# Attention over chunks' means in three widths (8, 16 and 32 means by block), with a rearranged first stage

## The chip, the cores and the metric

The kernel runs on one core of one Trainium2 chip. The metric is the device time of one execution in microseconds (us), the median of several runs. "The own time" of the profiled execution is the time of the one run that was profiled; its span is the time from its first to its last instruction.

## What is computed

The reference is a block of three layers over x, 4096 tokens of 256 values:

```python
x = x + 0.5 * ffn(layernorm(x))        # 16 experts and a shared one
x = x + attention(layernorm(x))
x = x + 0.5 * ffn(layernorm(x))        # same weights again
```

Only the attention matters here. The input is one sequence of 4096 tokens, so there are C = 32 chunks of T = 128 tokens, with H = 16 heads of 16 values:

```python
s_intra = einsum('bhctd,bhcsd->bhcts', q, k) * scale
intra   = einsum(softmax(s_intra), v)                  # inside each chunk of 128 tokens
k_means, v_means = k.mean(axis=3), v.mean(axis=3)      # one mean key and value for each chunk and head
s_inter = einsum('bhctd,bhjd->bhctj', q, k_means) * scale
s_inter = where(chunk c >= chunk j, s_inter, -inf)     # chunk c sees the means 0..c
inter   = einsum(softmax(s_inter), v_means)
out     = (intra + inter) @ wo.T + bo
```

All of it is in float32, where needed by splitting a value into a high and a low part (float32r) and adding three products.

## The kernel before

The three layers are three programs that stand one behind the other, with a barrier between them. The change touches only the middle one, the function `attention`. There is no scheduler: every engine has an order that is written out by hand, and semaphores between them.

**Blocks and chunks.** The 4096 tokens are 8 blocks (`NB`) of 512, each of 4 chunks (`TPB`) of 128. In what follows b is a block, n = 4b + j a chunk.

**Work of a block**, done ahead of the chunks that need it. `x_turn(b, c)` on TensorE transposes the normalised x (`at_xn`) into a PSUM bank (two instructions' worth, c = 0 and 1), `x_high` on ScalarE and `x_low` on VectorE make the two parts of it (`at_xt_part`) and the sums over each chunk. `project(b, k, g)` makes queries (k = 0) and keys (k = 1), two halves g each; ScalarE (`queries`, `keys_high`) and VectorE (`queries_low`, `keys_low`) split them. SyncE stores the parts to DRAM (`store_q`, `store_k`) and loads them back in another layout (`load_q`, `load_k`) into `at_q_stack` and `at_k_stack`. `values` makes v. `key_means` and `value_means` make the means from `at_x_means`, and GpSimd spreads them by head (`at_k_means_by_head`, `at_v_means_by_head`). The PSUM banks are two for scores (`at_scores`), one for the transposed scores (`at_scores_t`), three to turn things (`at_turn`), one for the attention over means (`at_inter_ps`, IB) and one for the heads (`at_heads_ps`, OB).

**Work of a chunk.** `scores` gives the maxima (VectorE, `maximum`), whose negatives go through a transpose (`shift_turn`), a copy and a small transfer (`load_shift`) into `at_q_stack`. `scores_turned(n, i)`, four groups of four heads through the one bank `at_scores_t`, alternate with their exponentials on ScalarE (`probs`). `products` multiplies them by v. The attention over means is: `inter_scores` on TensorE (for each half of the heads one matmul of 256 columns: 8 heads by 32 means), `inter` on VectorE (add the causal mask, take the maximum), `inter` on GpSimd (subtract it), `inter` on ScalarE (exponential), `inter_turn` (four transposes of 128 columns), `inter_turned` on ScalarE (copy), `inter_products` (four matmuls of 68 columns), `inter_heads` on VectorE. All 32 means take part in every chunk; the mask removes those that the chunk may not see. Then the heads are turned and multiplied by wo (`heads_turn`, `output`, one chunk later).

The body of a chunk on TensorE, which the steps below follow (the keyword tests `if nxt`, `if far`, `if n` are left out; n+2 and n+3 belong to the next block where they pass its end; the numbers are lines of the kernel before, 1817 to 1864):

```python
piece(0)                      # j==0: values(b+1, 0); j==1: x_turn(b+2, 0); j==2, 3: project(b+2, ...)
scores(n + 2, ..., 2); products(n, ..., 0); scores(n + 2, ..., 3)
heads_turn(n - 1); inter_turn(n)
products(n, ..., 1); scores_turned(n + 1, ..., 0)
output(n - 1); shift_turn(n + 2)
scores_turned(n + 1, ..., 1); inter_products(n, ...); products(n, ..., 2); scores_turned(n + 1, ..., 2)
piece(1); inter_scores(n + 1, ...); piece(2)
scores_turned(n + 1, ..., 3)
scores(n + 3, ..., 0); scores(n + 3, ..., 1)
products(n, ..., 3); piece(3)
```

VectorE's chunk is: `maximum(n+2, 2..3)`, `heads_low(n-1)`, `maximum_parts(n+2)`, piece(0), `output(n-1)`, `inter_heads(n)`, statistics or norm of block b+3 (j = 2, 3), `x_means(b+2)` (j = 2), piece(1), `inter(n+1)`, piece(2), `maximum(n+3, 0..1)`, `heads(n)`, piece(3). SyncE's chunk 4b is: `load_shift(4b+2)`, store the output of block b-1, `store_k(b+1)`, `load_q(b+1)`, `load_k(b+1, 0)`, `load_k(b+1, 1)`, `load_x`.

**The first stage** is what stands ahead of chunk 0: x and the weights (`at_w_raw`) come in, VectorE does the norm of blocks 0 and 1, the weights are split (`at_w_part`), blocks 0 and 1 are projected, GpSimd clears `at_k_stack` and fills `at_v` with ones, VectorE writes the ones and zeros of rows 96 to 99 of `at_k_stack` (L1658), and the scores of chunks 0 and 1 start. There each `project` takes the same bank, `TB[2]`, since `PART_PIECE` gives (0, 2) and `TURN_PIECE` both times 2.

## Time and profile before

| | us |
|---|---|
| median of 3 runs (2160.12 to 2165.27) | 2161.12 |
| own time of the profiled execution | 2169.01 |
| its span | 2167.1 |
| TensorE busy (matmul) | 1971.3 |
| VectorE busy | 1434.1 |
| ScalarE busy | 786.2 |
| GpSimd busy | 454.4 |

The profiled execution took 7.9 us more than the median. The attention is the stretch from 830 to 1331 us of the span; TensorE is busy in most of it, but not in its first 88 us.

### The profile page before, as it was taken

To read this page: it belongs to the slowest core of one execution; us is meant where nothing else is said; L and a number is where in the kernel's file an instruction comes from. 1 tells how busy PE (TensorE), PEld (TensorE's weight loads), DVE (VectorE), ACT (ScalarE), POOL (GpSimd) and SP (SyncE) were. 2 spreads that over 40 slices of the span, in tenths; PEclk is the share of its full clock that TensorE was granted. 3 is DMA by queue.
4 is the path that set the end of the run, shared out by engine and by line. 5 is a ranking of instruction groups with operands and counts; after the bars stand their busy time and mean duration, and the time that the engine had idled before them with its cause. 6 is when DMAs were issued, how large, how long until landed. Compare 5 with 4: busy or idle time off the path is not lost. (4 is left out here: it accounts for less than half of the span.)

```text
span 2167.1 us, 36366 instructions
## 1 busy us (share of the span) xinstructions
PE 1971.3 (91%) x12660; PEld 1741.3 (80%) x12660; DVE 1434.1 (66%) x3005; ACT 786.2 (36%) x1354; POOL 454.4 (21%) x346
## 2 busy tenths in 40 slices
PE   5999799999999993699999995799799999999997
PEld 4877688888888882599999884687688888888886
DVE  6774577777777753477777654777367777777773
ACT  6333233333333321244444433633233333333331
POOL 0001032323232323011111110000122323232322
PEclk9999899999999995699999997899899999999999
DMA  7412444444444422445454432721334444444441
GB/s 241 92 20 40 123 118 115 115 116 117 117 116 118 111 48 85 95 109 120 118 130 122 106 86 97 210 29 20 84 108 114 116 117 117 117 116 118 109 118 20
DMA packets 151894, 227.03 MB, mean 105 GB/s; under 512 B 23728, under 2 KB 99056, under 8 KB 151536
## 3 DMA queue, kind: packets, MB, share of 16 engines
q1 hardware_dynamic: 118768, 182.68, 29.5%
q0 software_dynamic: 33024, 43.01, 11.6%
q8 instruction: 61, 1.00, 0.2%
q14 instruction: 41, 0.34, 0.1%
HBM read 170.06 MB, written 63.44 MB: 108 GB/s over the span
## 5 line engine op out<-in xcount | busy, mean ns | idle before, releaser
L115 PEld LDWEIGHTS f_e_o<-f_w_part,f_e_h_part 128*128 128x128 f32 x3072 | 405.6, 190 | 29.8 <-DVE f_e_h_part L384 8.9
L115 PE MATMUL f_e_o<-f_w_part,f_e_h_part 128*128 128x256 f32 x3072 | 414.0, 285 | 7.7 <-DVE f_e_h_part L384 7.7
L115 PE MATMUL f_e_g<-f_xth,f_w_part 128*128 128x512 f32 x1024 | 373.0, 405 | 20.8 <-PEq L141 20.8
L361 ACT ACTIVATE f_e_gelu<-f_e_g 128x512 f32<-128x512 f32 x256 | 153.8, 601 | 614.7 <-PE f_e_g L115 614.7
L115 PE MATMUL f_e_u<-f_xth,f_w_part 128*128 128x512 f32 x1024 | 361.8, 394 | 0.0
L368 DVE TENSOR_TENSOR f_e_h<-f_e_gelu,f_e_u 128x512 f32<-128x512 f32 x256 | 175.4, 685 | 259.5 <-ACT f_e_gelu L361 167.0
L994 DVE TENSOR_TENSOR f_w_part<-f_w_raw,f_w_part 128x768 fp32r<-128x768 f32 x248 | 236.3, 953 | 71.3 <-ACT f_w_part L953 71.3
L115 PEld LDWEIGHTS f_e_g<-f_xth,f_w_part 128*128 128x128 f32 x1024 | 194.8, 190 | 57.7 <-issue 21.2
L115 PEld LDWEIGHTS f_e_u<-f_xth,f_w_part 128*128 128x128 f32 x1024 | 193.6, 189 | 43.8
L953 ACT ACTIVATE f_w_part<-f_w_raw 128x768 fp32r<-128x768 f32 x248 | 209.3, 844 | 27.4 <-DMA f_w_raw<-in_expert_w 27.2
L115 PE MATMUL f_e_g<-f_xtl,f_w_part 128*128 128x512 f32 x512 | 204.0, 398 | 0.0
L115 PE MATMUL f_e_u<-f_xtl,f_w_part 128*128 128x512 f32 x512 | 200.8, 392 | 0.0
L384 DVE TENSOR_TENSOR f_e_h_part<-f_e_h,f_e_h_part 128x512 fp32r<-128x512 f32 x256 | 177.3, 693 | 8.8
L914 POOL DMA_INDIRECT f_gathered<-table,f_index x120 | 124.2, 1035 | 264.8 <-DVE f_index L326 236.4
L924 POOL DMA_INDIRECT x_after_ffn<-f_e_out,f_index x60 | 105.6, 1761 | 278.6 <-ACT f_e_out L966 247.7
L924 POOL DMA_INDIRECT out<-f_e_out,f_index x60 | 106.0, 1767 | 275.5 <-ACT f_e_out L966 261.8
L1789 PE MATMUL at_heads_ps<-at_v,at_probs_t 128*128 128x102 f32 (+5 forms) x1024 | 136.8, 278 | 11.6 <-DVE at_heads L1567 10.9
L1789 PEld LDWEIGHTS at_heads_ps<-at_v,at_probs_t 128*128 128x128 f32 x1024 | 128.4, 197 | 15.4 <-issue 15.2
L375 DVE CAST f_e_h_part<-f_e_h 128x512 fp32r<-128x512 f32 x256 | 112.8, 441 | 8.8
L1385 ACT ACTIVATE at_probs_t<-at_scores_t 128x512 f32<-128x512 f32 x128 | 76.4, 597 | 114.8 <-PE at_scores_t L1751 114.8
L115 PEld LDWEIGHTS f_s_o<-f_w_part,f_s_h_part 128*128 128x128 f32 x768 | 98.9, 189 | 20.1 <-DVE f_s_h_part L384 9.1
L115 PEld LDWEIGHTS f_e_u<-f_xtl,f_w_part 128*128 128x128 f32 x512 | 96.8, 189 | 20.9
(213 smaller groups left out, 3036.0 us busy)
## 6 DMA issues: line engine op xcount, KB each, us to landing
f_w_raw<-in_expert_w SPq DMA_DIRECT2D x248, 384.0 KB, 3.0
at_q_stack<-q_rows SPq DMA_DIRECT2D x24, 512.0 KB, 8.6
at_k_stack<-k_rows SPq DMA_DIRECT2D x192, 64.0 KB, 5.9
table<-f_p_xn SPq DMA_DIRECT2D x16, 512.0 KB, 4.3
q_rows<-at_q_part SPq DMA_DIRECT2D x32, 256.0 KB, 2.4
k_rows<-at_k_part SPq DMA_DIRECT2D x32, 256.0 KB, 3.1
f_p_x<-in_x SPq DMA_DIRECT2D x8, 512.0 KB, 6.9
x_after_ffn<-f_s_y POOLq DMA_DIRECT2D x8, 512.0 KB, 5.8
```

The costliest lines, as they stand in the source:

```text
L115: ins = pe.matmul(out, lhs[a], rhs[b], start=first and n == 0, stop=last and n == 2, skip_group_check=True)
L361: self.nc.scalar.activation(self.GEL[u % 2][:], self.GP[u % 2][:], ACT.Gelu).then_inc(self.gelu_done, 1)
L368: dve.tensor_tensor(self.HF[u % 2][:], self.GEL[u % 2][:], self.UP[u % 2][:], ALU.mult).then_inc(self.hf_ready, 1)
L375: ins = engine.tensor_copy(self.HP[u % 2][0][:], self.HF[u % 2][:])
L384: engine.tensor_tensor(self.HP[u % 2][1][:], self.HF[u % 2][:], self.HP[u % 2][0][:].bitcast(F32), ALU.subtract).then_inc(self.ready, 1)
L914: pool.indirect_dma_start(XG[q][:, t, :], None, table, bass.IndirectOffsetOnAxis(IDX[q][:, t:t + 1], 0)).then_inc(gathered[q], 16)
L924: pool.indirect_dma_start(acc, bass.IndirectOffsetOnAxis(IDX[q][:, t:t + 1], 0), EO[q][:, t, :], None, compute_op=ALU.add).then_inc(scatte ...
L953: nc.scalar.activation(W[0][:, place(u), :], WR[:, u % RAW, :], ACT.Copy).then_inc(w_hi, 1)
L994: dve.tensor_tensor(W[1][:, place(u), :], WR[:, u % RAW, :], W[0][:, place(u), :].bitcast(F32), ALU.subtract).then_inc(w_lo, 1)
L1385: nc.scalar.activation(PT[r][i][:], ST[:], ACT.Exp, scale=SCALE).then_inc(sem["exp_ready"], 1)
L1789: ins = pe.matmul(OB[:, h * (HD + 1):e * (HD + 1)], PT[j % 2][i][:, q * P:(q + 1) * P], V[s][:, j, h:e, :].rearrange("p h d -> p (h d)"), ...
```

## The change

- **Three widths.** Blocks 0 and 1 attend over 8 means, blocks 2 and 3 over 16, blocks 4 to 7 over 32 as before (`MEANS`). The tiles are used by their leading part (`leading`). With 8 means all 16 heads fill one transpose of 128 columns and one matmul of 272; with 16 two transposes and two matmuls of 136. The scores take 64 or 128 columns for each half instead of 256. The scaled sums go to a tile without repeats, and VectorE copies them repeated into `at_x_means_again` (two more instructions a block); GpSimd writes the ones column of `at_v_means_by_head` anew in each block.
- **Ones by DMA.** The rows 96 to 99 of `at_k_stack` come by a transfer out of a small DRAM tensor instead of the CAST on VectorE.
- **Eight banks.** In the first stage the four `project(0, ...)` and the two `values(0, ...)` go to six banks; `project(1, ...)` takes three turning banks in turn.
- **Other orders.** In the first stage: GpSimd fills `at_v` only when block 0's norm is done and does the residual later; VectorE splits the weights of v and o after the keys of block 0; the norm of block 1 comes after these; the means of block 0 come after the scores of chunk 1; statistics and norm of block 2 move from ahead of chunk 0 into chunk 0, behind `inter_heads(0)`, and their root on ScalarE behind `probs(1, 3)`. `load_q(0)` is split by chunk (`load_first(j)`), each part ahead of `load_k(0, j)`, and `store_q` waits for less.

The core of the diff:

```diff
+MEANS = [8 if b < 2 else 16 if b < 4 else NC for b in range(NB)]
...
@@ SyncE
             sp.dma_start(X[0][:], x_v[:, 0:TPB, :]).then_inc(x_loaded[0], 16)
+            sp.dma_start(pair_rows, pairs).then_inc(sem["pairs_copied"], 16)
...
+            sp.wait_ge(sem["pairs_copied"], 16)
+            sp.dma_start(KB[STACK:SHIFTED].bitcast(F32).rearrange("r j p a k -> r (j p) (a k)"),
+                         pair_rows.unsqueeze(1).broadcast_to([SHIFTED - STACK, TPB * PAIRS, 2 * P])
+                         ).then_inc(sem["pairs_marked"], 16)
...
+            def load_first(j):
+                for t in range(TERMS):
+                    sp.dma_start(QE[0][2 * HD * t:2 * HD * (t + 1), :, j * P:(j + 1) * P].bitcast(F32),
+                                 q_parts[Q_KIND[t]][:, :, j * P:(j + 1) * P].rearrange("p r x -> r p x")
+                                 ).then_inc(first_loaded[j], 16)
...
             store_k(0)
-            load_q(0)
+            sp.wait_ge(sem["q_stored"], 16 * 2 * DC)
             for j in range(TPB):
+                load_first(j)
                 load_k(0, j)
@@ GpSimd
             pool.memset(KB[0:STACK].bitcast(F32), 0.0).then_inc(sem["k_zeroed"], 1)
-            pool.memset(XA[:], 0.0).then_inc(sem["clear"], 1)
-            for s in range(2):
-                pool.memset(V[s][:], 1.0).then_inc(sem["clear"], 1)
...
+            pool.memset(XK[:], 0.0).then_inc(sem["clear"], 1)
+            pool.wait_ge(nm.xn_ready, TPB)
             for s in range(2):
+                pool.memset(V[s][:], 1.0).then_inc(sem["clear"], 1)
...
-            residual(0)
             key_means(0, 0)
             value_means(0, 0)
+            residual(0)
@@ ScalarE, chunk 0
                     probs(n + 1, r, 3)
+                if n == 0:
+                    nm.root(act, 2, 0)
@@ VectorE, chunk 0
                 inter_heads(n)
+                if n == 0:
+                    statistics(2)
+                    norm(2)
@@ TensorE
             def inter_scores(n, j, s):
                 at_least(pe, sem["o2_ready"], n)
+                w = MEANS[n // TPB]
                 for g in range(DC):
-                    ins = pe.matmul(IB[:, g * D:(g + 1) * D], Q[s][:, g, j * P:(j + 1) * P],
-                                    KM[s][:, g].rearrange("p h j -> p (h j)"), start=True, stop=True)
+                    ins = pe.matmul(IB[:, g * GH * w:(g + 1) * GH * w], Q[s][:, g, j * P:(j + 1) * P],
+                                    leading(KM[s], H, w)[:, g * GH:(g + 1) * GH, :].rearrange("p h j -> p (h j)"),
+                                    start=True, stop=True)
...
-                for g in range(4):
+                for g in range(H * MEANS[n // TPB] // P):
...
+                r = P // MEANS[b]
+                w = r * (HD + 1)
+                for g in range(H // r):
...
@@ TensorE, first stage
+            pe.wait_ge(sem["w_lo"], 2)
+            for g in range(DC):
+                project(0, 0, g, S[g])
+            for g in range(DC):
+                project(0, 1, g, (ST, IB)[g])
             pe.wait_ge(sem["w_lo"], 4)
-            for k in range(2):
-                for g in range(DC):
-                    project(0, k, g)
-            for v in range(2):
-                values(0, v)
...
+            values(0, 0, TB[0])
+            values(0, 1, OB)
```

What this makes of VectorE's order in the first stage. The rows name line, instruction, output and inputs, and size. Before, behind the projections of block 1, up to the norm of block 2 (`at_k_part` is the low part of the keys, `at_std` and `at_rstd` belong to the norm, `at_minus_max` are the maxima):

```order
L1499 SCALAR_TENSOR_TENSOR at_k_part<-at_turn,at_bias_col,at_k_part 128x512 x2
L1658 CAST at_k_stack<-at_own_pair 4x8192
L1529 TENSOR_REDUCE at_minus_max<-at_scores 128x2x2 x4
L1537 CAST at_minus_max_part<-at_minus_max 128x16
L1539 TENSOR_TENSOR at_minus_max_part<-at_minus_max,at_minus_max_part 128x16
L1529 TENSOR_REDUCE at_minus_max<-at_scores 128x2x2 x4
```

And now, in the same place:

```order
L1535 SCALAR_TENSOR_TENSOR at_k_part<-at_turn,at_bias_col,at_k_part 128x512 x2
L1566 TENSOR_REDUCE at_minus_max<-at_scores 128x2x2 x4
L1574 CAST at_minus_max_part<-at_minus_max 128x16
L1576 TENSOR_TENSOR at_minus_max_part<-at_minus_max,at_minus_max_part 128x16
L1566 TENSOR_REDUCE at_minus_max<-at_scores 128x2x2 x4
L1574 CAST at_minus_max_part<-at_minus_max 128x16
L1576 TENSOR_TENSOR at_minus_max_part<-at_minus_max,at_minus_max_part 128x16
L1553 TENSOR_SCALAR at_k_means<-at_turn,at_bias_col 128x32 x2
L1559 TENSOR_TENSOR at_v_means_all<-at_turn,at_bias_row 128x256
```

The CAST is gone, and the means of block 0 have come behind the maxima of chunk 1. The second place is VectorE in chunk 0, from `inter_heads(0)` to `heads(0)`. Before:

```order
L1558 TENSOR_TENSOR at_inter_heads<-at_inter_ps,at_inter_recip 128x256
L1545 TENSOR_TENSOR at_inter<-at_inter_ps,const_causal 128x512
L1549 TENSOR_REDUCE at_inter_max<-at_inter 128x16
L1507 TENSOR_TENSOR at_v<-at_turn,at_bias_row 128x16x16 x2
L1529 TENSOR_REDUCE at_minus_max<-at_scores 128x2x2 x2
L1565 RECIPROCAL at_recip<-at_heads_ps 128x16
```

Now:

```order
L1596 TENSOR_TENSOR at_inter_heads<-at_inter_ps,at_inter_recip 128x256
L175 BN_STATS at_stats<-at_x 128x6 x4
L180 BN_AGGR at_meanvar<-at_stats 128x2 x4
L182 TENSOR_SCALAR at_vareps<-at_meanvar 128x4
L193 RECIPROCAL at_rstd<-at_std 128x4
...
L201 TENSOR_SCALAR at_xn<-at_x,at_meanvar,at_rstd 128x256 x4
L1583 TENSOR_TENSOR at_inter<-at_inter_ps,const_causal 128x128
L1587 TENSOR_REDUCE at_inter_max<-at_inter 128x16
L1544 TENSOR_TENSOR at_v<-at_turn,at_bias_row 128x16x16 x2
L1566 TENSOR_REDUCE at_minus_max<-at_scores 128x2x2 x2
L1603 RECIPROCAL at_recip<-at_heads_ps 128x16
```

The norm of block 2 now stands between `inter_heads(0)` and `inter(1)`, so `inter(1)`, the maxima of chunk 3 and `heads(0)` are queued behind it. The third place is TensorE at the start of the attention, first before and then now:

```order
L1689 MATMUL at_turn<-const_ident,at_xn 128x128 x8
L115 MATMUL at_turn<-at_xt_part,at_w_part 128x512 x24
L115 MATMUL at_turn<-at_w_part,at_xt_part 128x256 x24
L1714 MATMUL at_turn<-at_x_means,at_w_raw 128x32 x4
L1721 MATMUL at_turn<-at_w_raw,at_x_means 128x256 x2
L1689 MATMUL at_turn<-const_ident,at_xn 128x128 x8
```

```order
L1730 MATMUL at_turn<-const_ident,at_xn 128x128 x8
L117 MATMUL at_scores<-at_xt_part,at_w_part 128x512 x12
L117 MATMUL at_scores_t<-at_xt_part,at_w_part 128x512 x6
L117 MATMUL at_inter_ps<-at_xt_part,at_w_part 128x512 x6
L117 MATMUL at_turn<-at_w_part,at_xt_part 128x256 x12
L117 MATMUL at_heads_ps<-at_w_part,at_xt_part 128x256 x12
L1730 MATMUL at_turn<-const_ident,at_xn 128x128 x8
```

The projections and values have banks of their own, and the means (L1714, L1721) have left this place.

## Rows read from the trace of the kernel before

**Rows 1.** Stretches: us; busy PE, PEld, DVE, ACT, POOL; clock; DMA share; GB/s

```profile
830.00:918.00 88.00, 45.60 (x156) 34.47 (x157) 43.05 (x97) 20.28 (x33) 14.71 (x11) 0.60 0.40 105
918.00:1331.00 413.00, 390.59 (x2982) 369.75 (x2981) 278.09 (x669) 175.97 (x314) 61.85 (x59) 0.97 0.43 104
```

**Rows 2.** Timeline of the first stage: start us, us, engine, instruction [idle before]

```profile
837.52 1.97 POOL L1301 MEMSET at_v<- 128x1088 f32 x2
838.79 4.25 DVE L199 TENSOR_SCALAR at_xn<-at_x,at_meanvar,at_rstd 128x256 f32<-128x256 f32 x4
...
847.94 2.90 PE L115 MATMUL at_turn<-at_xt_part,at_w_part 128*128 128x512 f32 x6 [2.88 <-DVE at_xt_part L1480]
...
851.18 1.38 DVE L199 TENSOR_SCALAR at_xn<-at_x,at_meanvar,at_rstd 128x256 f32<-128x256 f32 x4
...
852.29 2.90 PE L115 MATMUL at_turn<-at_xt_part,at_w_part 128*128 128x512 f32 x6 [1.45 <-ACT at_q_part L1373]
...
865.65 2.93 PE L115 MATMUL at_turn<-at_w_part,at_xt_part 128*128 128x256 f32 x12 [1.56 <-DVE at_k_part L1499]
```

**Rows 3.** Timeline, from the projections of block 1 to chunk 0

```profile
870.10 13.45 SPq L1251 DMA_DIRECT2D at_k_stack<-k_rows  x24
...
875.27 1.04 PE L1689 MATMUL at_turn<-const_ident,at_xn 128*128 128x128 f32 x8
...
879.07 2.30 PE L115 MATMUL at_turn<-at_xt_part,at_w_part 128*128 128x512 f32 x6 [2.77 <-DVE at_xt_part L1480]
...
891.72 1.65 PE L115 MATMUL at_turn<-at_xt_part,at_w_part 128*128 128x512 f32 x6 [1.65 <-DVE at_k_part L1499]
...
894.90 4.42 DVE L1658 CAST at_k_stack<-at_own_pair 4x8192 fp32r<-4x8192 f32 x1
899.36 1.29 DVE L1529 TENSOR_REDUCE at_minus_max<-at_scores 128x4 f32<-128x512 f32 x2
...
909.40 1.31 PE L1751 MATMUL at_scores_t<-at_q_stack,at_k_stack 100*128 100x128 f32 x4
...
915.86 1.28 ACT L184 ACT_TABLE_LOAD   x1
```

**Rows 4.** Timeline, the end of chunk 0 and the start of chunk 1

```profile
928.73 0.60 ACT L1385 ACTIVATE at_probs_t<-at_scores_t 128x512 f32<-128x512 f32 x1 [2.10 <-PE at_scores_t L1751]
...
929.87 0.63 PE L1689 MATMUL at_turn<-const_ident,at_xn 128*128 128x128 f32 x4
...
931.08 1.11 PE L1789 MATMUL at_heads_ps<-at_v,at_probs_t 128*128 128x102 f32 x8 [0.34 <-DVE at_heads L1567]
```

**Rows 5.** Timeline of TensorE in chunk 1: instructions over means, and their neighbours

```profile
935.59 1.06 PE L1776 MATMUL at_inter_ps<-at_v_means_by_head,at_inter_t 128*128 128x68 f32 x8
936.48 1.07 PE L1789 MATMUL at_heads_ps<-at_v,at_probs_t 128*128 128x102 f32 x8
937.34 0.65 PE L1751 MATMUL at_scores_t<-at_q_stack,at_k_stack 100*128 100x128 f32 x4
937.82 0.63 PE L1689 MATMUL at_turn<-const_ident,at_xn 128*128 128x128 f32 x4
938.28 1.03 PE L1758 MATMUL at_inter_ps<-at_k_means_by_head,at_q 128*128 128x256 f32 x4
939.15 0.97 PE L1714 MATMUL at_turn<-at_x_means,at_w_raw 128*128 128x32 f32 x8
```

**Rows 6.** Waits of TensorE from 930 to 1250 us: in total, times, longest

```profile
PE at_scores L1734 <- DMA at_k_stack<-k_rows: 5.3, 5, 1.7
```

**Rows 7.** Timeline of one such wait, at the end of chunk 5

```profile
992.90 0.71 PE L1734 MATMUL at_scores<-at_k_stack,at_q_stack 96*128 96x256 f32 x4 [0.99 <-DMA at_k_stack<-k_rows]
```

**Rows 8.** Blocks 1 and 2, and the stretch behind block 2's wait

```profile
979.70:1032.20 52.50, 50.35 (x394) 47.73 (x394) 38.59 (x96) 24.50 (x43) 8.39 (x8) 1.00 0.51 122
1032.20:1086.50 54.30, 52.01 (x394) 48.96 (x394) 38.71 (x96) 24.50 (x43) 8.40 (x9) 0.97 0.50 119
...
1047.60:1051.00 3.40, 3.40 (x10) 2.68 (x10) 1.24 (x3) 0.00 (x0) 0.97 (x2) 0.57 0.61 83
```

More of the change, by code:

```diff
@@ L1197, in attention @@
         k_loaded = [m.sem(f"k_loaded{j}") for j in range(TPB)]
+        first_loaded = [m.sem(f"first_loaded{j}") for j in range(TPB)]
         block = ctx.enter_context(m.run())
@@ L1442, in _ @@
                 x_high(0, c)
+            for g in range(DC):
+                queries(0, 0, g, S[g])
+            for g in range(DC):
+                keys_high(0, g, (ST, IB)[g])
             nm.root(act, 1, 1)
-            for g in range(DC):
-                queries(0, 0, g)
-            for g in range(DC):
-                keys_high(0, g)
             for c in range(DC):
@@ L1457, in _ @@
                 probs(0, 0, i)
-            nm.root(act, 2, 0)
             inter(0)
@@ L1643, in _ @@
             for g in range(DC):
-                keys_low(0, g)
+                keys_low(0, g, (ST, IB)[g])
             x_means(0)
+            for k in range(2, 4):
+                weights_low(k)
+            norm(1)
             for v in range(2):
-                values(0, 0, v)
-            key_means(0)
-            value_means(0)
+                values(0, 0, v, (TB[0], OB)[v])
             for c in range(DC):
                 x_low(1, c)
-            x_means(1)
-            statistics(2)
             for g in range(DC):
@@ L1667, in _ @@
             inter(0)
-            norm(2)
             for n in range(NC):
@@ L1698, in project, with values @@
                 ins.then_inc(sem[("q_mm", "k_mm")[k]], 1)
-            def values(b, v):
-                t_ = take(TURN_PIECE[V_PIECE[v]], "v_ready", TPB * b + 2 * (v + 1))
+            def values(b, v, bank=None):
+                t_ = bank or take(TURN_PIECE[V_PIECE[v]], "v_ready", TPB * b + 2 * (v + 1))
                 for t in range(2 * v, 2 * v + 2):
```

157 lines of the change are left out of this document (91 added, 66 removed).

## The prediction

> **What bounds the kernel now.** I read the stretches first. Only the middle layer is touched, and it has two parts [rows 1]. From 918 us on the chunks run, and TensorE is busy 390.6 of 413 us at a clock of 0.97; PEld, the weight loads, for 369.8. So there TensorE is the bound, and what it no longer issues is gained unless a wait takes it. From 830 to 918 us, in the first stage, it is busy 45.6 of 88 us at a clock of 0.60: latency is the bound, and the timeline must be followed step by step. The waits of the chunks come third: TensorE stood five times, 5.3 us in all, for the keys of the next block [rows 6], once in each of blocks 1 to 5. That one decides how much of the saved work arrives.
>
> **The first stage.** Before, VectorE's normalisation took 4.25 us beside GpSimd's fills of `at_v` and the residual, and 1.38 us in block 1 with GpSimd still [rows 2]. The fills now wait for it: 2.9 us less. The first projection starts some 3 us earlier, at 844.9 instead of 847.94 [rows 2]. The fills now stand beside the splitting of weights instead. I put that at 0; the upper bound is the 1.97 us of the fills [rows 2]. The Trainium skill (SBUF — State Buffer, § Who interferes with whom) says that a VectorE instruction with two SBUF inputs is held up only by a GpSimd one that reads SBUF, which a fill does not; by it the term is 0. No row here sets those two side by side.
>
> Each projection of block 0 took 2.90 us and was followed by a wait of 1.45 us for the shared bank [rows 2]. With banks of their own, four run without a gap. At 2.90 us they end at 856.5; the same six matmuls took 1.65 us when the clock was up [rows 3], and I expect the clock up for the last two, since nothing interrupts them, so the end is 854.0. Low keys come 1.7 us later (855.7), then VectorE makes the means and splits two weights, some 2 us, and the values start near 858. Two times 2.93 us [rows 2] is 863.9. From the transposes of block 1 to its first projection it was 879.07 - 875.27 = 3.8 us [rows 3], so 867.7. Its four projections, two at 2.90 and two at 1.65 us, end at 876.8, and with the low keys VectorE is free at 878.4. All four low gives 881, all high 875.
>
> There the maxima of chunk 0 begin. Before they began at 899.36, since the CAST of 4.42 us stood ahead of them [rows 3]. Its work is a transfer now, issued some 50 us before it is needed, and costs nothing; if it had to be waited for it would be the 4.4 us again. Gain to here: 21.0 us.
>
> Are the scores' operands there? The stores of block 0's keys now go out near 856 and the loads start near 858, 9 to 12 us earlier than at 870.10 [rows 3]. Twenty-four loads took 13.45 us to issue; 36 at the same 0.56 us each take 20 us and end at 878. The store of block 1's queries stands behind them, then the shift of chunk 0, which is ready only near 882. So the loads hide, with 2 to 4 us to spare; if they run 5 us long, SyncE is late by that much less.
>
> The means of block 0 now stand between chunk 1's maxima and the first inter scores. Their first eight matmul records take 0.97 us [rows 5], the others about as long, and the hand-overs add some: 2.3 us on the path (1 to 3.5). Net gain of the first stage: 21.0 - 2.3 = **18.7 us**; the first turned scores come near 890.7 instead of 909.40 [rows 3].
>
> **The norm of block 2.** It stood ahead of chunk 0 beside TensorE's own work. Now VectorE meets it inside chunk 0, and its root on ScalarE stands behind `probs(1, 3)`. In the old trace's coordinates that exponential ends at 929.33 [rows 4]; a table load (1.28 us [rows 3]) and the root bring 930.9, five small steps of some 0.2 us and the normalisation of 1.38 us [rows 2] bring 933.3. TensorE wanted to transpose this block at 929.87 [rows 4]. Queued behind it on VectorE are `inter(1)`, the values, two maxima (1.29 us [rows 3]) and `heads(0)`, done near 936.8; the products of chunk 1 wait for that and began at 931.08 [rows 4]. Loss: **5.7 us** (3.5 to 7). Such a stall will also drop the clock; a fall costs about 1.8 us, the difference between block 1 (52.5 us, clock 1.00) and block 2 (54.3 us, 0.97) [rows 8], in whose wait's wake the clock was 0.57 [rows 8]. I take 2.5 us.
>
> **The widths.** TensorE's price of a step is the time from its start to the next one's [rows 5]. Inter scores: 939.15 - 938.28 = 0.87 us for four records of 256 columns. Narrower ones come near the 0.48 us that four records of 128 columns take (937.82 - 937.34); between that and the 0.10 us a record of the 32-column matmuls I take 0.48 for both widths: 0.39 less. Turns: four transposes of 128 columns, at the same 0.12 us a record; one of four remains with 8 means (0.36 less), two with 16 (0.24 less). Inter products: 936.48 - 935.59 = 0.89 us for eight records; with 8 means two records of 272 columns, by the 0.22 us of a 256-column record 0.46 us (0.43 less); with 16 four of 136 columns, 0.49 us (0.40 less). A chunk gains 1.18 us with 8 means and 1.03 with 16; eight of each make **17.7 us**. VectorE, ScalarE and GpSimd get shorter instructions too, which only shortens chains that already hide. The extra copies are two a block on VectorE, busy 278 of 413 us [rows 1], and count nothing; on the path they would be 0.4 us a block.
>
> **What is taken back.** At the end of chunk 4b+1 TensorE stood 0.99 us for the keys of block b+1 [rows 7]. SyncE's chain to them (shift, stores, load of queries, twelve loads of keys) starts with chunk 4b and is paced by DMA. Between its start and its end TensorE now has two products, two inter scores and one turn less: 2.00 us with 8 means, 1.82 with 16. The wait grows by just that in blocks 1, 2 and 3: **5.6 us** back. In block 0 there was no such wait, and the new stall of chunk 1 gives slack. The longer waits, about 3 us each, should drop the clock in all three blocks where one did so before: 2 x 1.8 = 3.6 us.
>
> **Sum.** -18.7 + 5.7 + 2.5 - 17.7 + 5.6 + 3.6 = -19.0 us. The profiled execution took 2169.0 us and would take 2150.0; its distance to the median of 2161.1 stays, so **2142.1 us**.
>
> **Rivals.**
> *More arrives.* The keys' chain shortens with the chunks, or the clock stays up; the trace speaks for it in that waits of 0.99 us left block 1 at clock 1.00 [rows 7, 8], against it in that the chain is transfers. Then neither the 5.6, the 3.6 nor the 2.5 us is paid: -18.7 - 17.7 + 5.7 = -30.7, 2130.4 us.
> *Less arrives.* The narrower inter scores save nothing (the weight loads, 369.8 of 413 us [rows 1], bind already), which takes 16 x 0.39 = 6.2 us, and the first stage's projections all stay at 2.90 us, 2.6 us. Then -10.2, 2150.9 us.
> *The transfers of the first stage set the end.* With queries in four parts the loads carry the same bytes in shorter pieces. If they took 36 instead of 20 us, the shift of chunk 0 would come 14 us later, and the gain of 18.7 would be 4.7: -5.0, 2156.1 us, no change that can be told.
> *Slower: the clock.* The narrow forms do less array work for the same weight loads. If that kept the clock at its lower level, each stretch like the one of 3.4 us at 0.57 costs 1.8 us [rows 8]; with 11 such more than counted the gain is gone, and through blocks 1 to 3 (157 us, 46 stretches) it would be +83 us, less the 19.0: 2225 us. Against it: PEld is busy 47.7 of block 1's 52.5 us [rows 8], and most of that stays. The Trainium skill (TensorE: Matmul & The Clock Gate, § HAM oscillation — how this bites in real kernels) warns that idle gaps between bursts of matmuls return the array to its lower clock; the trace agrees in block 2, whose 1.1 us wait was followed by 0.57.
>
> **How the numbers follow.** The forecast has 0.45, more 0.20, less 0.20, transfers 0.10, slower 0.05. 0.3% is 6.5 us, about what a measurement tells from no change: faster (below 2154.6 us) has 0.84, within 0.11, slower 0.05. The likeliest case alone spans 2137 to 2148. The range takes in the first two rivals and the bounds of the first stage: 2130 to 2153 us.
>
> **What the new profile would show.** The projections of block 0 without gaps into `at_scores`, `at_scores_t`, `at_inter_ps`; no CAST; the first `at_minus_max` some 48 us after the attention's start instead of 69; the first turned scores after 60 us instead of 79. A stall of TensorE of 5 to 7 us around the transposes of block 2 in chunk 1. Inter products of 272 and 136 columns; blocks 1 to 3 at 50 to 52 us, with waits of about 3 us for `at_k_stack`; blocks 4 to 7 as before. I am wrong if the waits for keys don't grow, if the loads of block 0 are still under way when the maxima are due, or if the clock sags where no wait stands.

## The result, and the profile after

The changed kernel takes 2135.02 us (median of 4 runs, 2131.64 to 2136.92) where the kernel before takes 2163.19 in the same rounds: a ratio of 0.9843 [0.9814, 0.9873]. Run once more beside other kernels it takes 2136.74, ratio 0.9865 [0.9839, 0.9891]. The forecast was 2142.1 with a range from 2130. Set on the 2161.1 us that it started from, the first ratio gives 2127, below the range, and the second 2132, just inside it. So the change brings 29 to 34 us instead of 19. The brackets are 95% intervals, and all ratios compare executions in the fast state only (one of e8, in the slow state, is left out). The profiled execution took 2133.9 us, its span is 2131.8.

The two stretches of the changed kernel, the first stage up to the end of chunk 1 and then all other chunks, in the columns of [rows 1]:

```profile
831.50:919.00 87.50, 56.58 (x289) 49.62 (x290) 48.64 (x132) 26.70 (x48) 15.74 (x12) 0.72 0.51 153
919.00:1298.00 379.00, 355.56 (x2729) 336.07 (x2727) 255.25 (x648) 158.63 (x299) 50.02 (x64) 0.97 0.40 103
```

The attention ends some 35 us earlier in this pair of profiles. Its first stage, the timeline that answers to [rows 2, 3]:

```profile
839.73 1.38 DVE L201 TENSOR_SCALAR at_xn<-at_x,at_meanvar,at_rstd 128x256 f32<-128x256 f32 x4
841.16 1.96 POOL L1373 MEMSET at_v<- 128x1088 f32 x2 [2.64 <-DVE at_xn L201]
841.47 1.29 DVE L1674 TENSOR_TENSOR at_w_part<-at_w_raw,at_w_part 128x512 fp32r<-128x512 f32 x2 [0.36 <-ACT at_w_part L1387]
...
846.14 4.83 PE L117 MATMUL at_scores<-at_xt_part,at_w_part 128*128 128x512 f32 x12 [3.01 <-DVE at_xt_part L1511]
850.80 1.57 PE L117 MATMUL at_scores_t<-at_xt_part,at_w_part 128*128 128x512 f32 x6
852.21 1.55 PE L117 MATMUL at_inter_ps<-at_xt_part,at_w_part 128*128 128x512 f32 x6
857.07 2.93 PE L117 MATMUL at_turn<-at_w_part,at_xt_part 128*128 128x256 f32 x12 [3.31 <-DVE at_w_part L1674]
...
865.36 6.05 PE L117 MATMUL at_turn<-at_xt_part,at_w_part 128*128 128x512 f32 x24 [2.86 <-DVE at_xt_part L1511]
...
872.83 1.97 DVE L1566 TENSOR_REDUCE at_minus_max<-at_scores 128x4 f32<-128x512 f32 x3
...
885.63 1.09 PE L1794 MATMUL at_scores_t<-at_q_stack,at_k_stack 100*128 100x128 f32 x4
```

Three things can be read here. The normalisation takes 1.38 us instead of the 4.25 of [rows 2], and the splitting of weights takes 1.29 us for two beside the fills of `at_v`, and 2.49 for four without them in e11 below: the term of 0 for that stands. The four projections of block 0 run without gaps. And the four of block 1 take 6.05 us together, all at the upper clock, where I had put 9.1. From the attention's first transfer (830.38 us before, 831.49 now) to the first maxima it is 41.34 us instead of 68.98, and to the first turned scores 54.14 instead of 79.02.

The stall of chunk 1, which answers to [rows 4]:

```profile
903.59 1.28 ACT L186 ACT_TABLE_LOAD   x1
904.88 0.20 ACT L186 ACTIVATE at_std<-at_vareps 128x4 f32<-128x4 f32 x1
905.12 0.18 DVE L193 RECIPROCAL at_rstd<-at_std 128x4 f32<-128x4 f32 x1 [2.98 <-ACT at_std L186]
...
908.84 1.09 PE L1730 MATMUL at_turn<-const_ident,at_xn 128*128 128x128 f32 x4 [4.58 <-DVE at_v L1544]
909.58 0.78 PE L1777 MATMUL at_scores<-at_k_stack,at_q_stack 96*128 96x256 f32 x2
910.66 2.00 PE L1835 MATMUL at_heads_ps<-at_v,at_probs_t 128*128 128x102 f32 x8 [0.31 <-DVE at_heads L1605]
```

It is there as forecast: the root waits behind `probs(1, 3)`, VectorE waits 2.98 us for the root, and TensorE 4.58 us for VectorE. The instructions over means, for [rows 5], with 8 means in chunk 2:

```profile
916.87 0.67 PE L1822 MATMUL at_inter_ps<-at_v_means_by_head,at_inter_t 128*128 128x272 f32 x2
917.38 1.02 PE L1835 MATMUL at_heads_ps<-at_v,at_probs_t 128*128 128x102 f32 x8
...
919.14 0.56 PE L1802 MATMUL at_inter_ps<-at_k_means_by_head,at_q 128*128 128x64 f32 x4
919.53 1.03 PE L1755 MATMUL at_turn<-at_x_means,at_w_raw 128*128 128x32 f32 x8
...
926.14 0.27 PE L1811 MATMUL at_turn<-const_ident,at_inter_probs 128*128 128x128 f32 x1
926.25 1.03 PE L1835 MATMUL at_heads_ps<-at_v,at_probs_t 128*128 128x102 f32 x8
```

By the starts, inter products take 0.51 us (before 0.89), inter scores 0.39 (0.87), the turn 0.11 (0.48): 1.23 us less in a chunk. With 16 means:

```profile
1012.83 0.38 PE L1811 MATMUL at_turn<-const_ident,at_inter_probs 128*128 128x128 f32 x2
1013.04 1.03 PE L1835 MATMUL at_heads_ps<-at_v,at_probs_t 128*128 128x102 f32 x8
...
1015.68 0.68 PE L1822 MATMUL at_inter_ps<-at_v_means_by_head,at_inter_t 128*128 128x136 f32 x4
1016.20 1.02 PE L1835 MATMUL at_heads_ps<-at_v,at_probs_t 128*128 128x102 f32 x8
...
1017.95 0.61 PE L1802 MATMUL at_inter_ps<-at_k_means_by_head,at_q 128*128 128x128 f32 x4
1018.40 0.98 PE L1755 MATMUL at_turn<-at_x_means,at_w_raw 128*128 128x32 f32 x8
```

0.52, 0.45 and 0.21 us: 1.06 us less. Then what is taken back. The longest wait for keys in the timeline, and the stretch around it:

```profile
970.12 1.19 PE L1777 MATMUL at_scores<-at_k_stack,at_q_stack 96*128 96x256 f32 x4 [2.73 <-DMA at_k_stack<-k_rows]
971.11 1.72 PE L1835 MATMUL at_heads_ps<-at_v,at_probs_t 128*128 128x68 f32 x8
```

```profile
968.00:978.00 10.00, 7.88 (x33) 7.07 (x34) 3.99 (x10) 1.36 (x4) 1.89 (x5) 0.66 0.57 120
```

TensorE waits 2.73 us where it waited 0.99 [rows 7], and what follows runs at the lower of the clock's two levels: the 68-column form takes 1.72 us for eight instead of 0.96. All waits of TensorE for keys between 930 and 1300 us, in total, times, longest; the kernel before, then the changed one:

```profile
PE at_scores L1734 <- DMA at_k_stack<-k_rows: 6.6, 6, 1.7
```

```profile
PE at_scores L1777 <- DMA at_k_stack<-k_rows: 8.4, 5, 2.7
```

The forecast had 5.6 us more; here it is 1.8. So the first stage gave more than forecast and the keys took less back. Why the keys arrive sooner than the sum expects was the question for the runs.

### The profile page after: what moved, and what is told of

Same layout as the page of the kernel before. It is cut to its first block and busy times, and to the rows that moved or that the text cites. A ratio compares the mean times of both kernels' runs of the same rounds, so it can differ in the third digit from the quotient of the medians.

```text
span 2131.8 us, 36160 instructions
## 1 busy us (share of the span) xinstructions
PE 1946.4 (91%) x12540; PEld 1722.4 (81%) x12540; DVE 1416.8 (66%) x3020; ACT 775.6 (36%) x1354; POOL 443.1 (21%) x352
## 5 line engine op out<-in xcount | busy, mean ns | idle before, releaser
L117 PEld LDWEIGHTS f_e_u<-f_xth,f_w_part 128*128 128x128 f32 x1024 | 193.2, 189 | 44.3
L1835 PEld LDWEIGHTS at_heads_ps<-at_v,at_probs_t 128*128 128x128 f32 x1024 | 129.3, 197 | 15.3 <-issue 13.9
```

What stands on the lines that cost most here:

```text
L117: ins = pe.matmul(out, lhs[a], rhs[b], start=first and n == 0, stop=last and n == 2, skip_group_check=True)
L1835: ins = pe.matmul(OB[:, h * (HD + 1):e * (HD + 1)], PT[j % 2][i][:, q * P:(q + 1) * P], V[s][:, j, h:e, :].rearrange("p h d -> p (h d)"), ...
```

## The experiments

Every ratio is to the kernel before in the same rounds; 0.001 is 2.2 us. The experiments were run in five groups (e1 to e4, e5 to e8, e9 to e12, e13 to e16, e17 and e18). Between two ratios, each with its interval, a difference is known to some 8 to 10 us to either side, so the profiles must carry what is smaller. "First maxima" is the time from the attention's first transfer to the first `at_minus_max` (changed kernel 41.3 and 42.2 us in its two profiles). A "period" is the time between GpSimd's subtractions of chunks 4b+1 and 4b+5, the length of a block.

### Parts of the change undone

**e1, all blocks at 32 means.** `-MEANS = [8 if b < 2 else 16 if b < 4 else NC ...]`, `+MEANS = [NC for b in range(NB)]`

> The changed kernel with 32 means in every block; all else of the change stays (first stage, orders, ones by DMA). Theory A (the saved TensorE work of 17.7 us arrives less what the growing waits for keys take back): slower than the changed kernel by 8 to 12 us, 2143 to 2147 us; blocks 1 to 3 again near 52.5 us each and the wait for keys back at 0.9 to 1.1 us. Rival B (the widths bring next to nothing, the whole gain is the first stage's and the clock's): within 3 us of the changed kernel, 2132 to 2138 us.

Measured: 0.9908 [0.9875, 0.9942], 2151.24 us. Against the changed kernel's 0.9843 and 0.9865 the widths bring 9 to 14 us net of what is taken back; the forecast's terms for that are -17.7 + 5.6 + 3.6 = -8.5. The ratios know this difference only to some 9 us to either side. In its profile TensorE waits for keys 1.2 us in all, where it waits 8.4 with the narrow chunks: the widths do lengthen that wait.

**e2, the norm of block 2 ahead of chunk 0 again.**

```diff
-                if n == 0:
-                    statistics(2)
-                    norm(2)
...
+            norm(2)
             for n in range(NC):
                 chunk(n)
```

> The changed kernel with the statistics of block 2 in the gap of VectorE behind those of block 1, the root of block 2 right behind that of block 1 (no table load), and the norm of block 2 ahead of chunk 0, behind inter(0). Theory A (the norm inside chunk 0 costs the stall of 4.6 us that TensorE shows ahead of the transposes of block 2, plus a fall of the clock): faster than the changed kernel by 5 to 8 us, 2127 to 2130 us, and no stall there. Rival B (chunk 0 has slack elsewhere and the wait reappears at the products or the heads): within 2 us of it.

Measured: 0.9808 [0.9773, 0.9843], 2129.71 us. From the first products of chunk 0 to those of chunk 1 it is 10.5 us instead of 15.9: the stall costs 5.3 us. In this profile chunk 0 starts 3.0 us later than in the changed kernel's, but not by the norm put ahead of it: the four projections of block 1 took 7.60 us instead of 6.05, part of them at the lower clock, and the first maxima came after 44.3 us, as they also do in e1 and e10, where the norm is where the change put it. From the first maxima to the first products it is 22.0 us in both kernels, and in e12, which has the same first stage, chunk 0 starts as early as in the changed kernel (63.2 and 63.3 us behind the first transfer). So the 5.3 us stand, the whole of what the norm's new place costs here.

**e3, SyncE: keys first.**

```diff
+                if j == 0 and b + 1 < NB:
+                    store_k(b + 1)
+                    load_q(b + 1)
+                    load_k(b + 1, 0)
                 if n + 2 < NC:
                     load_shift(n + 2)
```

(and the same three taken out behind the store of the output)

> The changed kernel with SyncE storing the keys of the next block, loading its queries and its first keys ahead of the shift and of the output's store. Theory A (TensorE's waits for keys at the end of each block's second chunk, 8.4 us in all, come from that place in SyncE's order: the keys are ready 7 us before SyncE stores them): the waits vanish, faster than the changed kernel by 8 to 15 us with the clock falls that follow them, 2120 to 2127 us. Rival B (the transfers' own rate sets the time): waits stay at 1 to 2.7 us, no change. Rival C (the shift comes late instead and the turned scores wait): slower by 1 to 5 us.

Measured: 0.9763 [0.973, 0.9796], 2118.43 us, 17 to 22 us faster than the changed kernel by its two ratios. TensorE waits for keys no more, and between 930 and 1250 us its clock never falls.

**e4, the CAST on VectorE again** (with its small tile `at_own_pair` at its old place in SBUF; the DMA of the ones goes).

> The changed kernel with the ones and zeros of the keys' last rows written by VectorE again, between the low keys of block 1 and the maxima of chunk 0. Theory A (it stands on the path): slower than the changed kernel by 4.4 us, 2139.4 us, and the first turned scores come 4.4 us later. Rival B (the maxima wait for something else there, loads or scores): less than 2 us.

Measured: 0.9953 [0.993, 0.9976], 2158.14 us. The first maxima come 5 to 6 us later, about the CAST's own 4.42, but the whole is 19 to 24 us slower than the changed kernel, where 4.4 had been expected. The waits for keys sum to 13.9 us although nothing near them was edited. This run broke the case open: the 32 bytes of `at_own_pair` push every tile behind it, the stacks of queries and keys too. The stacks begin at byte 117344 of each partition in the kernel before, which is 96 modulo 512, in the changed one at 116736, a multiple of 512, and in e4 at 32 modulo 512. The 608 bytes between the first two are three sizes ahead of the stacks that the change touched: `at_own_pair` is gone (32 less), the constant table `own_rows` is smaller (832 less), and the tiles of the means are larger (256 more).

### Where the stacks lie

Seven kernels (e5, e6, e7, e10, e11, e17, e18) have nothing but an unused tile more; no instruction differs. With 32 bytes it is (in e18 the tile stands behind `KB`)

```diff
+        m.sb("pad", [P, 8])
         QE = [m.sb(f"q_stack{s}", [P, PAIRS, BLK], F32R) for s in range(2)]
```

**e5 and e6, the changed kernel moved by 32 and by 64 bytes.**

> The changed kernel with 32 unused bytes in SBUF in front of the stacks of queries and keys, nothing else: every tile from the stack of queries on then begins 32 bytes further, at 32 modulo 64 as in the kernel before, where the changed kernel has both stacks at a multiple of 64. No instruction differs. Theory A (the transfers into the stacks are slower when their rows begin off a multiple of 64 bytes, and the change moved them onto one unasked): loads of the keys land later than the 4.5 us of the changed kernel, nearer the 6.0 us of the run with the cast back, the waits for keys grow from 2.7 us to about 3.5, and the whole takes 2145 to 2152. Theory B (place in SBUF does not matter; what the run with the cast back lost was lost to the order of its first stage): within 0.3% of the changed kernel, 2128 to 2141, and the median landing of the loads stays near 4.5 us.

> As the run with 32 unused bytes, but 64 of them: the stacks move and still begin at a multiple of 64 (no longer of 512). Theory A with 64 bytes as the unit: no difference from the changed kernel, 2128 to 2141, loads of the keys land in about 4.5 us. Theory A with a larger unit (512), or any move of the stacks being harmful: as the run with 32 bytes, 2145 to 2152. Theory B: no difference either.

**e7, the kernel before moved by 32 bytes (to 128 modulo 512); e8, the CAST back with its tile behind all others, so that the stacks stay.**

> The kernel before with 32 unused bytes in front of the stacks of queries and keys, nothing else, so that its stacks begin at a multiple of 64 bytes. Theory A: it gets faster by what the changed kernel got unasked, 8 to 15 us (2146 to 2153 where the kernel before is 2161), its loads of the keys land in less than the 5.2 us of before, and its waits for keys shrink from 1.7 us. Theory B: within 0.3% of the kernel before.

> The run with the cast back, but with the small tile of the cast placed behind all others, so that both stacks stay at a multiple of 64 bytes as in the changed kernel. Theory A: only what the cast itself costs the first stage is left of the 23 us by which that run was slower, that is 4 to 8 us over the changed kernel: 2138 to 2144, and periods of the later blocks as in the changed kernel. Theory B: as that run, 2155 to 2161.

Measured: e5 0.9917 [0.9885, 0.995], e6 0.9887 [0.9865, 0.9909], e7 0.995 [0.9929, 0.9972], e8 0.9901 [0.9872, 0.993]. e7 is faster than the kernel before with no instruction changed. In e6, whose stacks begin at a multiple of 64, the 512-byte packets take 45.2 ns against the changed kernel's 35.2 (table below), which rules out a unit of 64 bytes; its time alone would not, as its interval overlaps that of the changed kernel. The queue that carries all these loads, from 960 to 1300 us (packets, MB, share of 16 engines), in the changed kernel:

```profile
q1 hardware_dynamic: 37890, 35.12, 40.6%
```

and in e5:

```profile
q1 hardware_dynamic: 37637, 35.13, 45.2%
```

The same megabytes keep the engines busy for a tenth longer. By size it is the 512-byte packets almost alone, in which the stack of keys is loaded (a block's queries come in packets of 2048 bytes): on average over this stretch 38 ns in the changed kernel and 49 in e5, while those of 1024 bytes take 56 and 58 and those of 2048 bytes 119 and 120.

**e9, the changed kernel unedited beside these; e10, moved to the 96 modulo 512 of the kernel before; e11, the kernel before moved to a multiple of 512.**

> The changed kernel once more, unedited, on the same chip and in the same rounds as the kernels whose stacks are moved, since those were so far compared with runs of another call. Theory C (what counts is where the 512-byte rows of the stacks begin modulo 512 bytes: at 0 the 512-byte packets of the attention stage took 35 ns on average in the changed kernel, at 32 and 64 they took 48 and 45, at 96 in the kernel before 44): the changed kernel stays at about 0.984 of the kernel before, 2130 to 2138, and its 512-byte packets at about 35 ns. Theory D (those differences are between chips or calls): its ratio falls to about 0.989, like that of the shifted kernels, and its 512-byte packets take as long as theirs.

> The changed kernel with 96 unused bytes in front of the stacks, so that these begin at 96 modulo 512, as they do in the kernel before; no instruction differs. It shows the change without its unasked move of the stacks. Theory C: 512-byte packets at about 44 ns instead of 35, a wait for keys between the 2.7 us of the changed kernel and the 4.0 of the run with 32 bytes, and 2140 to 2150, so that 7 to 14 us of the change's gain were the move alone. Theory D: as the unedited changed kernel of the same call, within 0.3%.

> The kernel before with 416 unused bytes in front of the stacks, which then begin at a multiple of 512 as in the changed kernel; no instruction differs. Theory C: its 512-byte packets fall from 44 ns to about 35, its waits for keys from 1.7 us to under 1, and it takes 2146 to 2156 where the kernel before takes 2161: more than the run at 128 modulo 512, whose packets took 40 ns and whose ratio was 0.995. Theory D: within 0.3% of the kernel before or no better than that run.

**e17, the changed kernel moved by 256 bytes; e18, 32 bytes put behind the stacks**, so that only the values and what follows are moved.

> The changed kernel with 256 unused bytes in front of its stacks, so that they begin at 256 modulo 512. By the runs so far the mean of the 512-byte packets depends on where the stacks begin modulo 512: 35 to 36 ns at 0, 40 at 128, 43 to 44 at 96, 45 at 64, 46 to 48 at 32. Theory A (the unit is 256 bytes or less): packets at 35 to 36 ns and the ratio of the changed kernel, 0.984 to 0.987. Theory B (the unit is 512, a packet's own length): packets near or above 40 ns, ratio 0.989 to 0.994. The Trainium skill (DMA: Bandwidth & Descriptors, How a descriptor splits into AXI transactions) tells of pieces of 256 bytes that must begin at a multiple of 256, one more of them where a descriptor does not: by it theory A.

> The changed kernel with 32 unused bytes behind the stacks of queries and keys and ahead of the values: all that the other shifted kernels moved besides the stacks is moved here, the stacks are not. Theory A (it is the loads into the stacks that slow down): packets at 35 to 36 ns and the ratio of the changed kernel, 0.984 to 0.987. Theory B (another of the moved tiles does it, the values or the tile of the maxima that is a transfer's source): as the run with 32 bytes in front, 46 to 48 ns and 0.989 to 0.992.

All of them, with the mean of the 512-byte packets between 840 and 1320 us and TensorE's waits for keys (total, longest):

```
                   stacks mod 512   packets   waits for keys    ratio
before                   96         43.7 ns   6.6 us, 1.7      1
e7  before              128         40.4      1.9, 0.8         0.9950 [0.9929, 0.9972]
e11 before                0         36.0      2.6, 0.9         0.9956 [0.9936, 0.9975]
changed                   0         35.2      8.4, 2.7         0.9843 [0.9814, 0.9873]
e9  changed               0         35.2      8.2, 3.3         0.9865 [0.9839, 0.9891]
e18 changed, behind       0         34.9      7.2, 2.5         0.9867 [0.9840, 0.9893]
e17 changed             256         36.2      9.5, 3.3         0.9873 [0.9849, 0.9897]
e10 changed              96         43.1     12.1, 3.2         0.9941 [0.9918, 0.9965]
e6  changed              64         45.2     13.4, 3.5         0.9887 [0.9865, 0.9909]
e5  changed              32         47.8     16.4, 4.0         0.9917 [0.9885, 0.9950]
e4  CAST back            32         46.0     13.9, 3.6         0.9953 [0.9930, 0.9976]
e8  CAST back             0         35.8     10.4, 3.1         0.9901 [0.9872, 0.9930]
```

At 0 or 256 the packets take 35 to 36 ns, anywhere else more, the most just behind a boundary. e18 shows that it is the stacks and none of the tiles behind them. In the changed kernel the old place costs 16.4 us by the medians (e10 against e9, some 8 to either side), in the kernel before it cost 10.8 us (e11, some 4 to either side). The keys wait longest in the same kernels. In e10:

```profile
PE at_scores L1778 <- DMA at_k_stack<-k_rows: 12.1, 6, 3.2
```

From the attention's first transfer to its last store the profiles at 0 and 256 take 466 to 471 us (changed kernel, e9, e17, e18), those at 96, 32 and 64 take 476, 481 and 487 (e10, e5, e6), each in one execution. The times do not follow the packets further than this: e10 is the slowest of these three by ratio and has the quickest packets, and e11 at a multiple of 512 is no faster than e7 at 128, although it was expected to be. Of the 16.4 us between e9 and e10 their profiles show 5.0 inside the attention, and e10's profiled execution was the fastest of its six; so the cause of the loss is shown, the way of each microsecond is not. The Trainium skill (DMA: Bandwidth & Descriptors, § How a descriptor splits into AXI transactions) says that a descriptor is cut into pieces of 256 bytes, each of which must begin at a multiple of 256, so that one which starts off such an address needs a piece more. It tells this of reading; here the side that was moved is the one written. That 0 and 256 are equal and the rest slower agrees with it. An estimate from its count of beats makes 128 the dearest of the four places off such an address and 32 the cheapest, and the traces have them the other way round (40.4 and 47.8 ns), so the measured order stands.

e8, with its stacks in place, prices the CAST itself: its first maxima come 3.5 to 4.3 us later than in the two profiles of the changed kernel, near the 4.42 us of [rows 3]. Its ratio, 0.9901 against 0.9865, is too near to tell more.

### Prices without waits

**e12, e2 and e3 together.**

> The changed kernel with both edits that made it faster: the statistics and the norm of block 2 ahead of chunk 0 instead of in it (0.9808 alone, the changed kernel 0.9843), and in SyncE's order the store of the next block's keys, the load of its queries and the first load of its keys ahead of the shift's load and the output's store (0.9763 alone). Theory: the two lie at different places, chunk 0 and the first chunk of each block, and add: 0.973, 2110 to 2118. Rival: the norm's work ahead of chunk 0 only moves the start of chunk 0, which the faster keys had already hidden, and nothing adds: 2116 to 2122.

Measured: 0.9764 [0.9738, 0.9789], 2114.27 us, the lowest median of all, 1% under the changed kernel. GpSimd's subtraction of chunk 1 comes 5.9 us earlier than in e3, but the ratio is that of e3, so it isn't shown that the two add, nor that they don't.

**e13, one bank in the first stage again** (`project` and `values` of blocks 0 and 1 without their bank arguments, the new order kept).

> The changed kernel with its first stage in the one shared bank again, its new order and transfers kept. Theory A (the banks carry their share of the first stage as forecast: three gaps of 1.45 us between block 0's projections, and as many in block 1): the first maxima 7 to 10 us later than the 41.3 to 42.2 us of the changed kernel, and the whole by as much slower, ratio 0.989 to 0.991 (2143 to 2147) where the changed kernel has 0.9843 and 0.9865. Theory B (the new order alone does it, the gaps would lie beside VectorE's other work): the first maxima within 3 us of the changed kernel's and the ratio within 0.0015 of it.

Measured: 0.9941 [0.9918, 0.9964], 2155.47 us; first maxima at 57.25 us. In this profile the banks are worth 15 to 16 us of first stage, not 7 to 10. Its TensorE rows show both parts of it, the gaps and the clock: four of these five rows run at the lower level, where in the changed kernel all of block 1's projections run at the upper one:

```profile
851.44 2.90 PE L117 MATMUL at_turn<-at_xt_part,at_w_part 128*128 128x512 f32 x6 [1.45 <-ACT at_q_part L1401]
...
867.29 2.93 PE L117 MATMUL at_turn<-at_w_part,at_xt_part 128*128 128x256 f32 x12 [0.92 <-DVE at_v L1544]
871.23 1.94 PE L1730 MATMUL at_turn<-const_ident,at_xn 128*128 128x128 f32 x8 [1.01 <-DVE at_v L1544]
875.52 2.93 PE L117 MATMUL at_turn<-at_xt_part,at_w_part 128*128 128x512 f32 x6 [2.35 <-DVE at_xt_part L1511]
879.90 1.64 PE L117 MATMUL at_turn<-at_xt_part,at_w_part 128*128 128x512 f32 x6 [1.45 <-ACT at_q_part L1401]
```

**e14, keys first with 32 means in all blocks.**

> The changed kernel with SyncE's order of the keys-first run (ratio 0.9763) and all blocks at 32 means: the price of the widths where no wait for keys can give anything back. Theory A (the forecast's 17.7 us for 16 chunks): 0.9763 + 0.0082 = 0.9845, 2132 to 2138, and periods of the first four blocks 4.1 to 4.7 us longer each than in the keys-first run. Theory B (narrow inter scores save nothing, 6.2 us less): 0.9816, 2127 to 2131.

Measured: 0.9883 [0.9859, 0.9906], 2141.89 us. Neither kernel waits or lets the clock fall in blocks 1 to 4, so the windows give the price alone. Keys first, blocks of 8 and of 16 means and one of 32:

```profile
958.20:1005.00 46.80, 45.91 (x364) 43.63 (x363) 35.41 (x97) 21.61 (x43) 5.67 (x10) 1.00 0.52 139
1005.00:1052.00 47.00, 45.95 (x371) 43.88 (x370) 36.04 (x97) 22.26 (x43) 6.32 (x10) 1.00 0.50 137
1101.00:1152.70 51.70, 50.42 (x395) 47.60 (x394) 39.15 (x98) 24.52 (x43) 8.42 (x10) 1.00 0.46 125
```

and e14, the first two of these blocks with 32 means:

```profile
964.50:1016.20 51.70, 50.44 (x395) 47.64 (x394) 39.24 (x98) 24.52 (x43) 8.43 (x10) 1.00 0.45 124
1016.20:1067.90 51.70, 50.41 (x394) 47.59 (x394) 39.12 (x98) 24.52 (x43) 8.39 (x9) 1.00 0.47 124
```

The first is 4.9 us shorter, the second 4.7. From the first maxima to the subtraction of chunk 17, which holds all narrow chunks, it is 225.8 us in e3 and 247.4 in e14: 21.7 us less. The ratios differ by 0.012, 26 us with some 9 to either side, which holds that and the 17.7 of the forecast.

**e15, the kernel before at a multiple of 512, keys first.**

> The kernel before with its stacks at a multiple of 512 (ratio 0.9956) and SyncE's order of the keys-first run. Theory A (the gain of that order, 17 us in the changed kernel, was mostly waits and clock that the narrower chunks had brought on): here only the waits of 2.6 us and a fall or two of the clock are to be had, 0.991 to 0.9945. Theory B (the order is worth the same in any version): 0.9876 to 0.989.

Measured: 0.9931 [0.9906, 0.9956], 2151.25 us, some 5 us under e11 (their intervals overlap), where the changed kernel gained 17 to 22. That is theory A, at the edge of what the intervals tell; for it speaks that e11 had 2.6 us of waits to lose and the changed kernel 8.2 to 8.4. The blocks of e15 take 51.3 us, those of e14 51.7: the copies of the means cost at most 0.4 us a block.

**e16, e12 with 32 bytes in front of its stacks.**

> The fastest kernel so far (ratio 0.9764) with 32 unused bytes in front of its stacks. Theory A (slower 512-byte packets cost only where loads of keys are waited for): its packets rise from 31 ns to over 40, but with the keys ahead in the queue little of it shows, ratio up to 0.979. Theory B (slow packets cost the same wherever the order is): 0.983 to 0.984, as the 32 bytes cost the changed kernel 0.0052 to 0.0074.

Measured: 0.9776 [0.975, 0.9802], 2118.77 us. The packets take 38.1 ns instead of 31.3, less than the 40 expected, and nothing that can be measured is lost: theory A. In these kernels slow packets cost only where a load is waited for. The 31.3 ns also show that the mean of these packets depends on SyncE's order, so places are compared at the same order.

## Why the prediction was wrong

**The step that failed is the sum: it held no term for where the tiles lie.** It took the durations of transfers from the kernel before, in "SyncE's chain ... is paced by DMA", and the change moved the destination of those transfers from 96 modulo 512 to 0 unasked. That was worth 10.8 us in the kernel before and 16.4 in the changed one. With such a term the sum would have come to a gain of 30 to 35 us, and the runs gave 28.2 and 31.5 by the medians. No instruction in the diff says it; the sizes of the tiles ahead do.

Without it, the forecast's other terms can be compared like with like: e10 against the kernel before, both at 96 modulo 512. The runs give 0.9941 [0.9918, 0.9965], which is -8 to -18 us, -15.2 by the medians; at 0 modulo 512, e9 against e11, the medians give -20.7 (some 7 to either side). The forecast of -19.0 lies between, just outside the first interval. That it comes so near is in part luck, since several of its terms were off by a few us and partly cancel:

- **First stage, -18.7 us.** The first products come 21.4 us earlier in e10's profile than in the profile of before, 24.4 in the changed kernel's. The term was too small mostly by the clock: block 1's four projections took 7.58 and 6.05 us for a forecast 9.1 (two low, two high), block 0's four 7.1 and 7.6 for the same 9.1. The detour over the means was 2.8 us for a forecast 2.3.
- **What the first stage stood against.** The profiled execution of before had its first maxima at 68.98 us. In e7 and e15, whose first stage is the same code, they came at 60.7: there the third projection of block 0 already ran in 1.62 us instead of 2.90. In e7:

```profile
857.25 1.62 PE L115 MATMUL at_turn<-at_xt_part,at_w_part 128*128 128x512 f32 x6 [1.45 <-ACT at_q_part L1374]
```

So against such executions of before the gain of the first stage is 8.3 us smaller; how often they occur is not known. The forecast added its terms to one profile of the slower kind. The spans of e10 and before differ by 23.0 us where the medians differ by 15.2; most of that is e10's own profiled execution, 6.8 us under its median.
- **The norm of block 2, +5.7 us.** 5.3 by e2: right, and the norm costs nothing visible where it stood before.
- **The widths, -17.7 us.** 21.7 by the profiles of e3 and e14; 0.39 and 0.45 us for the inter scores where 0.48 was taken for both.
- **The keys' wait, +5.6 us.** At the same place of the stacks it grew from 6.6 to 12.1 us (e10), by 5.5; at a multiple of 512 from 2.6 to 8.2, by 5.6. The mechanism was right too: e10's first three waits are 3.02, 3.17 and 2.52 us where they were 0.99, 1.14 and 0.92, and the later ones are no longer in sum. The 1.8 that the first pair shows is this growth less what the quicker packets gave back.
- **The clock, +2.5 and +3.6 us.** From 930 to 1310 us, or to the attention's end where that comes sooner, TensorE spent 20.5 us at the lower level before and 27.3 in e10: 6.8 us more, by the 1.8 us for 3.4 of [rows 8] a loss of 3.6. At a multiple of 512 it was more: 6.8 us in e11, 20.4 and 30.7 in the two profiles of the changed kernel, a loss of 7 to 13. So this term changes with the execution, and at that place it was too small. The stretch behind the stall, 6.8 us more, is absent in e2: 3.6 instead of 2.5.

The rival "more arrives" (2130.4) ended nearer the time, but not by its reason: it has no growth of waits, and they grew. The rival on the first stage's transfers fell: no maxima or turned scores waited for a load there. "Less arrives" fell with the 0.39 and 0.45 us of the inter scores. The slower one fell too; with narrow forms and no waits the clock stayed at 1.00 through blocks 1 and 2 (e3). What remains open is why offsets of 32 and 64 bytes cost a packet more than 96 and 128, how the slower packets turn into all of the 16.4 us, and why some executions of the same first stage bring the clock up 17 us or more earlier than others.

## What to carry to other kernels

Before you credit or blame an edit for what transfers do, compare where the tiles begin in both kernels; an edit of one tile's size moves all that are allocated behind it. Test it with an unused tile in front. And shorten TensorE's work only together with the queue that feeds it: SyncE's order was worth some 5 us before the chunks got shorter and 17 to 22 after, and once no load is waited for, slow packets cost nothing that can be measured (e16).

## What the runs showed of the hardware, unexpected

- 512-byte packets from DRAM to SBUF take on average 35 to 36 ns where their rows begin at a multiple of 256 bytes, and 40, 43 to 44, 45 and 46 to 48 ns at 128, 96, 64 and 32 bytes behind a multiple of 512 (twelve profiles above, all with the old order of SyncE; with the keys first 31 ns at 0 and 38 at 32). The quickest quarter takes 27 ns everywhere; it is the slower ones that grow.
- The same first stage ran in 60.7 us (e7, e15) or in 69.0 and 69.2 (before, e11) up to its first maxima. Its instructions are the same; the clock came up 25 us behind the first transfer in the first two, and 43 and 54 in the others.
